# First products of three more pairs among the mixes and scores, and sums of a pair that read PSUM

## What was changed

The order of the pairs becomes 1, 3, 5, 6, 7, 0, 2, 4. P1 and P2 of pairs 1, 3 and 5 run behind the scores of their own pair, among the mixes, from the high and low parts made for the scores, in banks 4 and 5 in turn; VectorE takes them at once into SBUF and finishes their C11 later. The bias of the dense layer is loaded in two halves earlier, the blocks of the weight are loaded, split and subtracted earlier, and T1 and T2 are rounded among the mixes. GpSimd makes S1 of pairs 1 and 3 among the mixes, and later makes S1 to S4 of the next pair one at a time between the low parts. In a pair's sums, W5 stays in P5's bank, X = W5 + EV goes to SBUF, C22 is summed in P7's bank, and C12 takes X in one sum in place of two; the SBUF to SBUF sum of C22 is gone. C12's x is loaded where S2's source lay.

```diff
-PAIR_ORDER = [6, 7, 0, 1, 2, 3, 4, 5]
-PRODUCTS = [(p, s) for s in (6, 7, 0, 1) for p in ("P1", "P2")]
-PRODUCTS += [(p, s) for p in ("P6", "P5", "P7", "P4", "P3") for s in (6, 7)]
+PAIR_ORDER = [1, 3, 5, 6, 7, 0, 2, 4]
+PRODUCTS = [(p, s) for s in (1, 3, 5, 6) for p in ("P1", "P2")]
+PRODUCTS += [(p, s) for p in ("P6", "P5", "P7", "P4", "P3") for s in (1, 3)]
+for _s, _t in ((5, 7), (6, 0), (7, 2), (0, 4)):
+    PRODUCTS += [("P6", _s), ("P5", _s), ("P7", _s), ("P1", _t), ("P4", _s), ("P3", _s), ("P2", _t)]
...
-FREED_AFTER = {"P1": "E1", "P2": "C11", "P6": "EV", "P5": "W5", "P7": "EU", "P4": "C21", "P3": "C12"}
+FREED_AFTER = {"P1": "E1", "P2": "C11", "P6": "EV", "P5": "X", "P7": "C22", "P4": "C21", "P3": "C12"}
...
         def bank_of(p, s):
-            return in_turn[AT[p, s] % len(in_turn)]
+            n = AT[p, s]
+            return banks[4 + n % 2] if n < EARLY else banks[(n - EARLY) % 6]
...
-            def combine(s):
-                n = PAIR_ORDER.index(s)
-                if n >= 2:
-                    pool.wait_ge(added, ADDED_AT["C22", PAIR_ORDER[n - 2]])
...
+            def make_s1(s):
+                n = PAIR_ORDER.index(s)
+                if n >= 2:
+                    pool.wait_ge(left_lo, SPLIT_AT["P5", PAIR_ORDER[n - 2]] + 1)
...
+            for product in SPLITS[SPLIT_AT["P3", 3] + 1:]:
+                p, s = product
                 lower_left(product)
+                n = PAIR_ORDER.index(s) + 1
+                if n < PAIRS:
+                    if p == "P6":
+                        make_s1(PAIR_ORDER[n])
...
             def upper(i):
                 act.wait_ge(y_kept, i + 1)
+                if i in (6, 10, 14):
+                    act.wait_ge(product_done, AT["P2", (i - 4) // 2] + 1)
...
-            def take_w5(s):
-                dve.wait_ge(taken, TAKEN_AT["EV", s])
-                dve.tensor_tensor(e1_of(s), product_of("P5", s), ffn_bias[:, BANK:2 * BANK], ALU.add).then_inc(taken, 1)
+            def take_x(s):
+                bank = product_of("P5", s)
+                dve.tensor_tensor(bank, bank, ffn_bias[:, BANK:2 * BANK], ALU.add).then_inc(taken, 1)
+                dve.wait_ge(taken, max(TAKEN_AT["W5", s], TAKEN_AT["EV", s]))
+                dve.tensor_tensor(e1_of(s), bank, left_of(s, 0, 0), ALU.add).then_inc(taken, 1)
...
-            def sum_c22(s):
-                dve.wait_ge(taken, max(TAKEN_AT["EU", s], TAKEN_AT["W5", s]))
-                dve.tensor_tensor(c22_of(s), e1_of(s), left_of(s, 1, 0), ALU.add).then_inc(taken, 1)
...
             def finish_c22(s):
-                finish(c22_of(s), "C22", s)
+                bank = bank_of("P7", s)[:, :]
+                dve.wait_ge(taken, max(TAKEN_AT["EU", s], TAKEN_AT["X", s]))
+                dve.tensor_tensor(bank, bank, e1_of(s), ALU.add).then_inc(taken, 1)
+                finish(bank, "C22", s)
...
             def finish_c12(s):
                 bank = product_of("P3", s)
-                dve.wait_ge(taken, TAKEN_AT["EV", s])
-                dve.tensor_tensor(bank, bank, left_of(s, 0, 0), ALU.add).then_inc(taken, 1)
-                dve.wait_ge(taken, TAKEN_AT["Q3", s])
+                dve.wait_ge(taken, TAKEN_AT["X", s])
                 dve.tensor_tensor(bank, bank, e1_of(s), ALU.add).then_inc(taken, 1)
                 finish(bank, "C12", s)
...
+                if i == 4:
+                    split_w("B11", 0)
+                    split_w("B11", 1)
+                if i == 6:
+                    dve.wait_ge(ffn_b_loaded[0], 16)
+                    take_e1(1)
+                    keep_c11(1)
...
+                if i == 10:
+                    take_e1(3)
+                    keep_c11(3)
+                    diff_w("T2", "B22", "T1", 0)
+                    diff_w("T2", "B22", "T1", 1)
+                if i == 12:
+                    diff_w("T4", "B21", "T2", 0)
+                    diff_w("T4", "B21", "T2", 1)
+                if i == 14:
+                    take_e1(5)
+                    keep_c11(5)
+            split_w("T2", 0)
             take_e1(6)
...
             for i in range(4, TILES):
+                mix_next(i)
                 if i % 2 == 0:
-                    mix_next(i)
                     turn_scores(i // 2 - 2)
+                    if i in (6, 10, 14):
+                        whole_product("P2", i // 2 - 2)
                 else:
-                    mix_next(i)
                     score(i // 2 - 1)
+                    if i in (5, 9, 13):
+                        whole_product("P1", i // 2 - 1)
             whole_product("P1", 6)
             turn_scores(6)
             score(7)
             whole_product("P2", 6)
             turn_scores(7)
-            whole_product("P1", 7)
-            whole_product("P2", 7)
+            whole_product("P6", 1)
```

More of the change, by code:

```diff
@@ L54 @@
 SPLIT_AT = {product: n for n, product in enumerate(SPLITS)}
[L60 to L69, removed]
-FREED_AFTER = {"P1": "E1", "P2": "C11", "P6": "EV", "P5": "W5", "P7": "EU", "P4": "C21", "P3": "C12"}
+TAKEN = [("E1", 1), ("C11", 1), ("E1", 3), ("C11", 3), ("E1", 5), ("C11", 5), ("E1", 6), ("C11", 6), ("EV", 1), ("EV", 3),
+         ("W5", 1), ("X", 1), ("W5", 3), ("X", 3), ("EU", 1), ("EU", 3), ("C22", 1), ("C21", 1), ("C22", 3), ("C21", 3),
+         ("C12", 1), ("C12", 3)]
+FINISHED = [("C11", 6), ("C11", 1), ("C22", 1), ("C11", 3), ("C21", 1), ("C22", 3), ("C21", 3), ("C12", 1), ("C12", 3), ("C11", 5)]
+for _s, _t in ((5, 7), (6, 0), (7, 2), (0, 4)):
+    TAKEN += [("EV", _s), ("W5", _s), ("X", _s), ("EU", _s), ("E1", _t), ("C22", _s), ("C21", _s), ("C12", _s), ("C11", _t)]
+    FINISHED += [("C22", _s), ("C21", _s), ("C12", _s), ("C11", _t)]
+TAKEN += [("EV", 2), ("W5", 2), ("X", 2), ("EU", 2), ("C22", 2), ("C21", 2), ("C12", 2),
+          ("EV", 4), ("EU", 4), ("W5", 4), ("X", 4), ("C22", 4), ("C21", 4)]
+FINISHED += [("C22", 2), ("C21", 2), ("C12", 2), ("C22", 4), ("C21", 4), ("C12", 4)]
+FREED_AFTER = {"P1": "E1", "P2": "C11", "P6": "EV", "P5": "X", "P7": "C22", "P4": "C21", "P3": "C12"}
 BLOCKS = ("C11", "C22", "C21", "C12")
+TURN_OF = {}
+for _b in BLOCKS:
+    for _s in [s for b, s in FINISHED if b == _b]:
+        TURN_OF[_b, _s] = sum(1 for b, s in TURN_OF if b == _b)
 TAKEN_AT = {step: n + 1 for n, step in enumerate(TAKEN)}
@@ L140, in adaln_ffn_kernel @@
         cond_bias = sb("cond_bias", [P, R], F32)
+        ones_rows, cond_b_sb, bias_parts, one_hot_subj = under(
+            ("ones_rows", [P, P], F32R), ("cond_b_sb", [2 * S, D], F32), ("bias_parts", [2 * S, D], F32R), ("one_hot_subj", [2 * S, B], F32))
         s1_keep = sb("s1_keep", [P, 2, HC, P], F32)
-        more = sb("more", [P, 3, BANK], F32)
+        more = sb("more", [P, 4, BANK], F32)
+        hit_any, = under(("hit_any", [K, P], BF16))
         scores_t = sb("scores_t", [P, 2 * P], F32)
@@ L185, in home @@
         def home(block, s):
-            return {"C11": more[:, 0, :], "C12": more[:, 2 if s == PAIR_ORDER[1] else 1, :],
+            return {"C11": late[:, 3, :], "C12": flat(y_half(2 * s, 0)),
                     "C22": flat(y_half(2 * s + 1, 1)), "C21": flat(y_half(2 * s, 1))}[block]
@@ L199, in adaln_ffn_kernel @@
         bias_banks = [banks[4], banks[5]]
[L201 to L203 removed]
+        EARLY = 8
+        last_banks = [banks[(len(PRODUCTS) - 1 - EARLY) % 6], ps_score]
         def bank_of(p, s):
[L206 removed]
+            n = AT[p, s]
+            return banks[4 + n % 2] if n < EARLY else banks[(n - EARLY) % 6]
         subj_loaded, cond_b_loaded, cent_loaded = sem("subj_loaded"), sem("cond_b_loaded"), sem("cent_loaded")
[L209 removed]
+        assign_loaded, ffn_b_loaded = sem("assign_loaded"), [sem(f"ffn_b_loaded{h}") for h in range(2)]
         first_x_loaded = sem("first_x_loaded")
@@ L313, in _ @@
             load_c11(6)
-            load_c12(6)
-            load_c12(7)
             store("C11", 6)
[L317 to L320, removed]
             load_c11(1)
+            load_c22(1)
+            load_c22(3)
             store("C11", 1)
[L323 to L333, removed]
+            load_c11(3)
+            load_c21(1)
+            load_c21(3)
+            load_c12(1)
+            load_c12(3)
+            store("C22", 1)
+            store("C11", 3)
+            load_c11(5)
+            store("C21", 1)
+            store("C22", 3)
+            store("C21", 3)
+            store("C12", 1)
+            store("C12", 3)
+            store("C11", 5)
+            for s, t in ((5, 7), (6, 0), (7, 2), (0, 4)):
                 load_c22(s)
                 load_c21(s)
+                load_c11(t)
                 load_c12(s)
-                load_c11(s + 2)
                 store("C22", s)
@@ L340, in _ @@
                 store("C12", s)
-                store("C11", s + 2)
+                store("C11", t)
+            load_c22(2)
+            load_c21(2)
+            load_c12(2)
+            store("C22", 2)
+            store("C21", 2)
+            store("C12", 2)
             load_c22(4)
@@ L346, in _ @@
```

(162 more changed lines are left out.)

161 lines of the change are left out of this document (65 added, 96 removed).

## The computation

```
w = weights[subjects]; b = biases[subjects]            # 32 batches, 64 channels, T = 1024
y = einsum('bct,bcd->bdt', x, w) + transpose(b)        # the mix; y as 2048 rows x 1024
dots = softmax(y @ centroids.T / 0.1)                  # 64 clusters
hits = dots > 0.01
query_sel = any(hits, axis=1); row_sel = any(hits, axis=0)[assignments]
dense = y @ ffn_weight.T + ffn_bias                    # 2048 x 1024 x 1024
out = x + where(query_sel[:, None] & row_sel[None, :], dense, 0)
```

## Baseline

| | us |
|---|---|
| median of 3 runs | 241.61 (240.45 to 245.38) |
| the profiled execution: its own time | 240.21 |
| its span in the trace | 238.4 |
| busy: TensorE / VectorE / GpSimd / ScalarE | 214.6 / 196.7 / 143.3 / 71.3 |
| mean granted clock of TensorE | 0.968 |

### One profiled run, no edit

How to read it: one execution, slowest core, us unless ns; L and a number is a source line. 1 busy time by engine, 2 the same in 40 slices (tenths; PEclk the granted TensorE clock), 3 DMA queues, 4 the chain that set the end, 5 groups by cost and what they waited for, 6 DMA issues and landing times.

```text
span 238.4 us, 3183 instructions
## 1 busy us (share of the span) xinstructions
PE 214.6 (90%) x1124; PEld 183.2 (77%) x1124; DVE 196.7 (83%) x250; ACT 71.3 (30%) x111; POOL 143.3 (60%) x101
## 2 busy tenths in 40 slices
PE   6799899969766599999997999999999999999990
PEld 6688899959654477888885888888888888888880
DVE  7186898999999998999999799479569759839785
ACT  2163475254310425932203213212212222212100
POOL 1434344123298496555479689679679859899300
PEclk9799999988988799999999999999999999999998
DMA  4789897970000000223332442342252242250342
GB/s 139 233 257 391 276 379 260 351 236 3 0 0 0 4 0 29 103 88 133 89 132 90 135 133 88 131 133 91 90 174 84 92 141 82 100 165 33 129 150 88
DMA packets 17040, 31.17 MB, mean 131 GB/s; under 512 B 4160, under 2 KB 4416, under 8 KB 17024
## 3 DMA queue, kind: packets, MB, share of 16 engines
q1 hardware_dynamic: 16704, 30.42, 37.3%
q10 hardware_dynamic: 320, 0.54, 0.7%
HBM read 22.57 MB, written 8.39 MB: 130 GB/s over the span
## 4 chain that ended last, share of the span: by engine, by line
PE 49%; DVE 25%; DMA 7%; SPq 7%; issue 6%; POOL 3%; ACT 2%; DVEq 0%
PE bank L853 45%; DVE y_all L536 4%; DVE b_lo L556 4%; DVE t_raw L566 4%; SPq L252 3%; DMA mix_w<-cond_w_dram 3%; DVE y_lo L365 2%; PE bank L789 2%; DMA more<-x_dram 2%; DMA out_dram<-more 2%; SPq L248 1%; SPq L240 1%; DVE t_lo L556 1%; DMA subj_i<-subjects_dram 1%; DVE bank L612 1%
## 5 line engine op out<-in xcount | busy, mean ns | idle before, releaser
L389 POOL TENSOR_TENSOR y_lo<-y_all,y_hi 128x512 fp32r<-128x512 f32 x43 | 59.4, 1387 | 29.2 <-ACT y_hi L479 29.1
L479 ACT ACTIVATE y_hi<-y_all 128x512 fp32r<-128x512 f32 x43 | 26.9, 631 | 98.8 <-PE bank L853 58.6
L853 PE MATMUL bank<-t_hi,y_hi 128*128 128x512 f32 x128 | 49.9, 390 | 1.6 <-POOL y_lo L389 1.6
L853 PE MATMUL bank<-t_lo,y_hi 128*128 128x512 f32 x128 | 49.8, 389 | 0.0
L853 PE MATMUL bank<-t_hi,y_lo 128*128 128x512 f32 x128 | 49.8, 389 | 0.0
L365 POOL TENSOR_TENSOR y_lo<-y_all,y_hi 128x1024 fp32r<-128x1024 f32 x8 | 19.1, 2385 | 37.7 <-ACT y_hi L428 37.7
L853 PE MATMUL bank<-b_hi,y_hi 128*128 128x512 f32 (+1 forms) x96 | 38.1, 396 | 0.0
L853 PE MATMUL bank<-b_lo,y_hi 128*128 128x512 f32 (+1 forms) x96 | 37.5, 391 | 0.0
L853 PE MATMUL bank<-b_hi,y_lo 128*128 128x512 f32 (+1 forms) x96 | 37.4, 390 | 0.0
L789 PE MATMUL bank<-mix_w,y_all 128*128 128x128 f32 x256 | 33.6, 287 | 3.4 <-issue 2.2
L789 PEld LDWEIGHTS bank<-mix_w,y_all 128*128 128x128 f32 x256 | 31.5, 200 | 4.9 <-issue 3.3
(11 more groups left out here) (87 smaller groups left out, 315.1 us busy)
## 6 DMA issues: line engine op xcount, KB each, us to landing
y_all<-x_dram SPq DMA_DIRECT2D x15, 512.0 KB, 5.2
y_all<-x_dram SPq DMA_DIRECT2D x18, 256.0 KB, 3.0
b_raw<-ffn_w_dram SPq DMA_DIRECT2D x4, 1024.0 KB, 5.5
more<-x_dram SPq DMA_DIRECT2D x16, 256.0 KB, 3.3
out_dram<-y_all SPq DMA_DIRECT2D x16, 256.0 KB, 2.0
out_dram<-more SPq DMA_DIRECT2D x15, 256.0 KB, 2.0
mix_w<-cond_w_dram SPq DMA_DIRECT2D x32, 16.0 KB, 3.6
cond_bias<-ffn_b_dram SPq DMA_DIRECT2D x1, 512.0 KB, 4.6
```

The source lines that it names most:

```text
L389: pool.tensor_tensor(lo, left_source(product), hi.bitcast(F32), ALU.subtract).then_inc(left_lo, 1)
L479: act.activation(left_parts(product)[0], left_source(product), ACT.Copy).then_inc(left_hi, 1)
L853: mm = pe.matmul(bank[:, columns], a[:, c, :], b[:, c, columns], start=(c == 0 and m == 0), stop=(c == HC - 1 and m == 2))
```

## Forecast, written ahead of the run

Bound by VectorE up to about 120 us, behind it by TensorE. Sum: 241.6 - 5.0 (earlier first P3) - 1.6 (GpSimd's wait) - 0.5 (cheaper sums, idle time) = 234.5 us, range 229.5 to 239.5 us.

## On the chip

The edit cost 5.6% of the run time.

The changed kernel took 255.33 us (median of 4 runs, 253.94 to 258.69); the kernel before took 241.63 us beside it (4 runs). The ratio is 1.0565, with a 95% interval of 1.048 to 1.065: 5.7% slower. One of the four executions of each kernel (258.69 and 245.38 us) was a slow one, and all ratios here leave such executions out. The profiled execution took 253.94 us, with a span of 252.1 us and a mean granted clock of 0.945, against 238.4 us and 0.968 before. TensorE was busy 218.0 us, VectorE 186.7 (10.0 less than before), GpSimd 134.8 and ScalarE 70.4.

A forecast was written before the change was run, and what follows sets the result against it.

The forecast's parts named there:

- So I expect that split near 116.5 us again.: VectorE's last split of a weight block: near-equal work between products up to it, so it ends near 116.5 us as before.
- the first P3: Product needing VectorE's last split; began at about 121.5 us before, was to begin at 116.5 us, with 40 products following.
- The rival to the forecast: 20 to 70 us: mixes end about 8 us later, VectorE starves, last split at 124.5 us, kernel 243 us; no separate chance.
- The chance of 0.06 for slower: Whole kernel: chance 0.06 of slower by over 2%, beside 0.68 for faster by over 2% and 0.26 for within 2%.
- The expected gain of 5.0 us: Start of the first P3: 121.5 - 116.5 = 5.0 us gained, as it begins when VectorE's last split ends.
- the 1.6 us of GpSimd's wait that I had entered: Before 128.58 us: 1.6 us gained, as S1 of the next pair no longer waits for C22 of two pairs earlier.
- plus 0.5 us: Credit of 0.5 us for cheaper sums and additions and VectorE's 3.2 idle us in 20 to 45 us.
- some 15 us of VectorE's work saved over eight pairs: Cheaper PSUM sums and C22 additions: some 15 us, nearly all behind 120 us, where VectorE's slack makes it buy nothing.

## Looking back

### Why the prediction was wrong

The forecast was 234.5 us, faster by 3%; the kernel took 255.3 us, slower by 5.7%.

**The main cause.** TensorE and VectorE run their programs in order, and the change put P1 and P2 of its first pair ahead of the mixes of tiles 6 and 7 while the blocks of the weight that they need were still to be split. TensorE waited 3.7 and 3.4 us there, the mix of tile 7 ended at 49.9 us in place of 31.7, and VectorE was busy 13.2 of the 30 us from 20 to 50 us in place of 26.8. Of its 15.0 us of waits for mixes there, 10.7 us lie at tiles 6 and 7 behind those products; the other 4.3 us lie at tile 5, whose mix weights TensorE had to wait for; the load of B21 stands ahead of them now. With the same matmuls in the same places but no wait for the split (right operands that were ready) the kernel took 243.1 us, 12.2 us less. With the two products moved behind the mix of tile 7 it took 246.0 us, 9.3 less. The Trainium skill, "TensorE: Matmul & The Clock Gate", section "Step-by-step: what each phase is for", says that only weight loads are pulled ahead and "The MATMULs themselves stay in program order". The trace agrees: no matmul of the mix of tile 6 ran while P1 waited, up to 35.0 us, though that mix ran at 27.6 us before and at 30.5 us in a kernel with the loads of the changed one and the products cut short and without a wait.

**The step that failed: "So I expect that split near 116.5 us again."** The prediction took it that VectorE's last split of a weight block, B22's, would end when it did before, since VectorE had as much work ahead of it. It ended at 135.4 us:

```profile
133.71 1.71 DVE L612 TENSOR_TENSOR b_lo<-b_raw,b_hi 128x1024 fp32r<-128x1024 f32 x1
```

The count of VectorE's work was right: up to the split of T3 it was busy 92.8 us before and 93.8 us after. What failed was to turn equal work into an equal end. VectorE's idle time up to there grew from 13.5 to 29.6 us, since its work comes from TensorE's mixes, and I moved products ahead of the mixes without asking what those products wait for. Even with the first wait gone and the second down to 2.8 us the split ended at 120.7 us: in the new order it stands behind two sums that take P7's results, so it cannot run before TensorE has done P7, and P7 waits for T3.

**The split that binds was another one.** I took the first P3, which needs B22. The first P3 began at 136.93 us, and TensorE had been running without a break since the first P7, which needs T3, at 123.46 us. Before, the first P7 began at 110.6 us (the 128.58 us of the unbroken stretch of before, less 1.6 us of waiting and six products of 2.73 us). The books close: 12.9 us later there, 2.4 us more because 504 matmuls took 117.0 us in place of 504 x 0.2274 = 114.6, at the start's lower clock (0.50 from 124.4 to 127.0 us), and 1.6 us less for GpSimd's wait that went, which makes 13.7 us, as much as the spans differ (252.1 less 238.4).

**The second wait was not seen.** The eight early products use two banks in turn, so P1 of pair 6 waited for VectorE to take P1 of pair 5, which stood behind the hits and the low part of tile 15: 6.9 us. With VectorE taking it earlier the changed kernel took 252.2 us, 3.2 us less (the intervals overlap slightly), and the kernel without the weight wait 239.0 us in place of 243.1 (ratios 0.9894 and 1.0065, intervals apart).

**The rival to the forecast named the right place.** "The mixes end about 8 us later, VectorE starves behind them" is what happened, but the last mix ended 25 us later (85.5 us in place of 60.3), and the rival was priced at 243 us from TensorE's added time alone. That added time was worth nothing that could be measured: with the six products cut to a quarter, and no weight wait, the kernel took 242.3 us against 243.1 with them whole. The waits made the loss. VectorE added tile 14 at 86.5 us in place of 61.7. It was still 13 us late (74.7 us) in the kernel without the weight wait and with pair 5's products taken earlier, which took 239.0 us: that much came with work of VectorE moved ahead of that tile, and does not show in the time. Most of the other 12 us are the waits' (2.1 us of them had come by tile 5, ahead of both). The chance of 0.06 for slower was far too small for a mechanism whose rows were at hand.

**The expected gain of 5.0 us did not exist either.** With both waits reduced the kernel took 239.0 us, and with the new sums alone and no product moved 238.7 us. The prediction said that VectorE binds up to about 120 us. In the kernel before TensorE was busy in all of the 35 us from 80 to 115 us. Two stretches of it (length; busy time and instructions of PE, PEld, DVE, ACT and POOL; granted clock; DMA share and GB/s):

```profile
90.00:100.00 10.00, 10.00 (x44) 7.71 (x43) 8.96 (x11) 7.76 (x10) 5.81 (x4) 1.00 0.14 52
100.00:115.00 15.00, 15.00 (x68) 12.40 (x67) 14.58 (x17) 5.53 (x8) 7.83 (x6) 1.00 0.35 121
```

So TensorE's earlier products, with the rest as it was, could only bring the first P7 from 110.6 us forward to the end of T3's split: 4.3 us at best with that split at 106.3 us. With both waits reduced it ended at 109.5 us, which leaves 1.1 us, and the 504 matmuls behind it took 116.2 us in place of 114.6, which takes that back. The same 93 to 95 us of VectorE's work stand ahead of T3's split in the two kernels and in the two variants whose work was added up, and TensorE's earlier products cannot shorten it.

**What was right.** The sums with a PSUM operand take 0.69 us in place of 1.75, and C22's additions 0.69 in place of 1.60. With these sums and the earlier S1 alone, and no product moved, the kernel took 238.7 us (ratio 0.9904), 2.7 us less, against the 1.6 us of GpSimd's wait that I had entered plus 0.5 us; in the traces the gain is 1.4 us of span, about that wait. The prediction counted some 15 us of VectorE's work saved over eight pairs; its busy time fell by 10.0 us, as the old sum and the old addition took 1.46 and 1.37 us in the mean over all pairs. The Trainium skill, "GPSIMD Engine Reference", section "Specifications", lists the SBUF interfaces as shared with VectorE, with contention for VectorE's instructions with two SBUF inputs. The trace agrees: before, the SBUF to SBUF sum of C22 took between 0.686 and 1.753 us, and sums with one operand in PSUM 0.68 to 0.70 us. The sum that started at 117.16 us, while GpSimd ran a subtraction from 116.87 to 118.16 us, took 1.55 us; the one at 120.68 us, with GpSimd idle until 120.84 us, took 0.69 us.

### What to carry to other kernels

Work moved into an idle engine's gap goes into its program order: before you price its duration, ask for each moved instruction what it waits for, where that is produced in the other engine's program, and whether its producer stands behind something that the moved instruction now holds up. Equal work on the limiting engine is not an equal finish; ask what feeds it. If an engine is full up to the point that releases another, filling the second engine's gaps ahead of that point gains no more than the slack between that point and the use of what it releases; here that was 4.3 us at first and 1.1 us in the end.

### What the runs showed of the hardware that was not expected

TensorE's clock after short waits. After 4.42 us of idle time, P7's first matmuls were granted the lower of two levels (1.2 of 2.4 GHz; the granted clock was 0.50 from 124.4 to 127.0 us): start to start 0.43 us against 0.23 in the matmuls of the same shape 5 us earlier. After 6.86 us of idle time, pair 6's P1 took 4.5 us in place of 2.73 (granted clock 0.50 from 94.3 to 97.8 us). TensorE in the changed kernel:

```profile
118.42 0.39 PE L911 MATMUL bank<-t_lo,y_hi 128*128 128x512 f32 x1
118.65 0.39 PE L911 MATMUL bank<-t_hi,y_lo 128*128 128x512 f32 x1
123.46 0.80 PE L911 MATMUL bank<-t_hi,y_hi 128*128 128x512 f32 x1 [4.42 <-DVE t_lo L612]
124.05 0.63 PE L911 MATMUL bank<-t_lo,y_hi 128*128 128x512 f32 x1
124.48 0.63 PE L911 MATMUL bank<-t_hi,y_lo 128*128 128x512 f32 x1
```

A wait can also be paid later. After 3.74 us of idle time P1 of pair 1 began at the upper level (granted clock 1.00 from 35.0 to 36.5 us) and fell to the lower one six matmuls on (0.51 from 36.5 to 39.0 us):

```profile
36.30 0.42 PE L911 MATMUL bank<-b_hi,y_lo 128*128 128x512 f32 x1
36.53 0.62 PE L911 MATMUL bank<-b_hi,y_hi 128*128 128x512 f32 x1
36.94 0.63 PE L911 MATMUL bank<-b_lo,y_hi 128*128 128x512 f32 x1
```

But after 3.43 us of idle time P2 of pair 1 kept the upper level, and its twelve matmuls took 2.86 us from the first start to the next instruction's. Stretches with the one and the other (length; busy time and instructions of PE, PEld, DVE, ACT and POOL; granted clock; DMA share and GB/s):

```profile
35.00:40.00 5.00, 4.96 (x17) 4.15 (x18) 0.00 (x0) 0.00 (x0) 0.00 (x0) 0.66 1.00 375
45.00:50.00 5.00, 4.91 (x31) 4.41 (x32) 0.73 (x4) 1.53 (x3) 0.66 (x1) 1.00 0.28 100
```

So of the four waits the one of 3.43 us cost 0.1 us on top of its own length, and those of 3.74, 4.42 and 6.86 us cost 1.7, 2.4 and 1.8 us (the product's time less 2.73 us; for 3.74 us with the 0.4 us that the mix behind it lost, for 4.42 us over all 504 matmuls).
